# Reordering of the side work of the second layer: gate products between input products, the two silus together, skip products ahead of the norm

**Profile.** One profiled execution on the slowest core, in us unless ns is written; L12 is line 12 of the kernel. 1 busy time (PEld: TensorE's weight loads), 2 busy tenths in 40 slices (PEclk: granted clock), 3 DMA queues, 4 the chain that ended last, 5 costly groups with the idle time before them and its releaser, 6 DMA issues.

```text
span 4480.6 us, 80902 instructions
## 1 busy us (share of the span) xinstructions
PE 4244.2 (95%) x31358; PEld 3461.6 (77%) x31358; DVE 4059.0 (91%) x3943; ACT 3941.2 (88%) x6176; POOL 3821.8 (85%) x1533
## 2 busy tenths in 40 slices
PE   9999899899899999999999999999999999999998
PEld 5458788788788864468888888888888888888887
DVE  6669999999999977669999999999999999999996
ACT  4569999999999964479989999999999999999995
POOL 3349999899899973259999999999999999999996
PEclk9999999999999999999999999999999999999999
DMA  4012122121121211032232422422422423323221
GB/s 166 1 30 65 61 66 65 53 64 64 53 64 66 64 65 41 1 60 69 94 69 80 82 67 78 82 70 81 87 70 74 79 78 93 65 75 69 72 82 40
DMA packets 241389, 303.33 MB, mean 68 GB/s; under 512 B 116448, under 2 KB 175712, under 8 KB 241008
## 3 DMA queue, kind: packets, MB, share of 16 engines
q1 hardware_dynamic: 241008, 298.15, 23.9%
HBM read 289.84 MB, written 8.26 MB: 67 GB/s over the span
## 4 chain that ended last, share of the span: by engine, by line
PE 41%; ACT 38%; DVE 13%; issue 5%; POOL 3%; DMA 0%; DVEq 0%; SPq 0%; POOLq 0%; ACTq 0%
PE psum L1137 11%; PE psum L1121 10%; ACT weights_c L1744 10%; PE psum L850 8%; ACT work L1765 7%; ACT work L1744 6%; DVE work L2255 6%; ACT weights_c L1765 6%; PE psum L1243 5%; DVE weights_c L2255 3%; PE psum L1118 2%; ACT L1461 2%; ACT modulation L1744 2%; POOL work L2678 1%; PE psum L1326 1%
## 5 line engine op out<-in xcount | busy, mean ns | idle before, releaser
L2678 POOL TENSOR_TENSOR work<-work,weights_a 128x2048 f32<-128x2048 f32 x512 | 1980.7, 3881 | 36.7 <-DVE work L2255 34.2
L2255 DVE TENSOR_TENSOR_SCAN work<-weights_c,psum 128x512 f32<-128x512 f32 x1316 | 1507.2, 1202 | 55.9 <-PE psum L1121 39.1
L1137 PE MATMUL psum<-ident,work 128*128 128x128 f32 x8192 | 1232.7, 274 | 13.1 <-POOL work L2678 12.6
L2678 POOL TENSOR_TENSOR weights_c<-weights_c,weights_a 128x2048 f32<-128x2048 f32 x256 | 990.7, 3879 | 13.8 <-DVE weights_c L2255 12.4
L1121 PE MATMUL psum<-ident,work 128*128 128x128 f32 x5464 | 952.4, 277 | 44.8 <-DVE weights_c L2255 13.3
L1137 PEld LDWEIGHTS psum<-ident,work 128*128 128x128 f32 x8192 | 963.8, 142 | 19.6 <-POOL work L2678 19.1
L1744 ACT ACTIVATE work<-work,decay 128x504 f32<-128x504 f32 x1172 | 819.0, 709 | 46.8 <-DVE weights_c L2255 25.6
L1121 PEld LDWEIGHTS psum<-ident,work 128*128 128x128 f32 x5464 | 659.6, 142 | 237.2 <-issue 130.6
L1121 PE MATMUL psum<-ident,weights_c 128*128 128x128 f32 x4432 | 782.6, 278 | 47.8 <-DVE work L2255 28.0
L2255 DVE TENSOR_TENSOR_SCAN weights_c<-work,psum 128x512 f32<-128x512 f32 x586 | 677.5, 1202 | 23.5 <-PE psum L1121 21.4
L2255 DVE TENSOR_TENSOR_SCAN work<-work,psum 128x512 f32<-128x512 f32 x586 | 675.9, 1201 | 25.2 <-PE psum L1121 16.9
(11 more groups left out here) (230 smaller groups left out, 6198.3 us busy)
## 6 DMA issues: line engine op xcount, KB each, us to landing
weights_a<-c_rows SPq DMA_DIRECT2D x384, 512.0 KB, 3.7
work<-b_diagonals SPq DMA_DIRECT2D x240, 128.0 KB, 2.4
weights_c<-b_diagonals SPq DMA_DIRECT2D x112, 128.0 KB, 2.5
b_diagonals<-weights_c SPq DMA_DIRECT2D x1, 4096.0 KB, 18.2
weights_c<-in_L_cond_fwd_in_w SPq DMA_DIRECT2D x8, 512.0 KB, 5.4
weights_c<-in_L_cond_fwd_xproj_w SPq DMA_DIRECT2D x4, 1024.0 KB, 7.0
weights_c<-in_L_cond_bwd_in_w SPq DMA_DIRECT2D x8, 512.0 KB, 5.3
weights_c<-in_L_cond_bwd_xproj_w SPq DMA_DIRECT2D x4, 1024.0 KB, 7.1
```

The lines of the kernel that those rows point to most:

```text
L1137: last = nc.tensor.matmul(PS[:, i, k * P:(k + 1) * P], flat[:, at:at + P], IDENT[:, :], start=begins and k == 0, stop=ends and k == DC - 1 ...
L2255: v.tensor_tensor_scan(buf["ring"][s % RING][:, along, j], buf["decay"][q % DECAYS[l]][:, along], PS[:, 4 + q % LOOKAHEAD, along], 0.0, AL ...
L2678: g.tensor_tensor(state, state, row.unsqueeze(2).broadcast_to([P, T, DC]), ALU.mult).then_inc(ss["prod_ready"], 1)
```

**Timings so far.**

- time, median of 3: 4480.66 us (4478.26 to 4488.74)
- profiled execution, its own time: 4482.45 us
- its span: 4480.6 us
- PE busy: 4244.2 us (95%)
- VectorE (DVE) busy: 4059.0 us (91%)
- ScalarE (ACT) busy: 3941.2 us (88%)
- GpSimd (POOL) busy: 3821.8 us (85%)
- chain that ended last: PE 41%, ACT 38%, DVE 13%, issue 5%, POOL 3%

**Computes.**

```python
def _mamba(h, ...):
    x, z = jnp.split(h @ in_proj_W, 2, axis=-1)
    x = _silu(conv_of_4_taps(x) + conv_b)
    xdbl = x @ x_proj_W
    dt = softplus(xdbl[..., :16] @ dt_proj_W + dt_proj_b)
    # hst = hst * exp(dt * A) + dt * B * x ;  y = hst . C   over 64 positions, 32 states
    return (ys + Dp * x) * _silu(z) @ out_proj_W

h = _ln(x, norm1_w, norm1_b) * (1 + s1) + sh1
x = x + g1 * (_mamba(h) + flip(_mamba(flip(h))))
h = _ln(x, norm2_w, norm2_b) * (1 + s2) + sh2
return x + g2 * ((_silu(h @ w1) * (h @ w2)) @ w3)
```

**Change tried.**

- Runs 3 and 5: the products gate1 and gate2 move from ahead of the variance of the norm to behind the input products in0 and in1, with their copies on ScalarE. The jobs behind gate0 (variance, in0, ...) come at earlier step numbers; in0, in1 and in2 lie further apart; in3 and what follows stays where it was.
- Runs 3 and 5: the silu of the gate, which had a table load ahead of it and one behind it, is done inside the pair of table loads of the silu of x, behind the copy of in3.
- Run 1: both skip products are done at steps 4 and 8, ahead of the norm's scaling; before, the first came between `scaled` and `h`, and the second behind `h`. In runs 3 and 5 they stay.

```diff
--- before.py
+++ after.py
@@ -150,13 +150,15 @@
     if r == RUNS:
         jobs += [("var", KC, 10)]
     if gated:
-        jobs += [(f"gate{j}", KC, 3) for j in range(HIDDEN1)]
+        jobs += [(f"gate{j}", KC, 3) for j in range(1 if first else HIDDEN1)]
     if r < RUNS and norms:
         jobs += [("var", KC, 3 if tail or gated and not first else 16)]
     if gated and not first:
         jobs += [(f"up{j}", KC, 3) for j in range(HIDDEN1)]
     if first:
-        jobs += [(f"in{j}", KC, 7 if r < 0 else 10) for j in range(DC - 1)] + [("in3", KC, 15 if gated else 12), ("bc", DC, 3)]
+        for j in range(DC - 1):
+            jobs += [(f"in{j}", KC, 7 if r < 0 else 10)] + ([(f"gate{j + 1}", KC, 3)] if gated and j < HIDDEN1 - 1 else [])
+        jobs += [("in3", KC, 15 if gated else 12), ("bc", DC, 3)]
         jobs += [(f"up{j}", KC, 3) for j in range(HIDDEN1)] if gated else []
     if head:
         jobs += [(f"dt{j}", 1, 4) for j in range(DC)]
@@ -229,14 +231,14 @@
         if norms:
             a += ["square"] if not (first and gated) else []
             v += ["mean", "normed"]
-            g += ["scaled", "skip0", "h", "skip1"] if r % 2 else ["scaled", "h"]
+            g += ["skip0", "skip1", "scaled", "h"] if r == 1 else ["scaled", "skip0", "h", "skip1"] if r % 2 else ["scaled", "h"]
         if head and r % 2 == 0:
             a += ["bc"]
         if r == RUNS:
             a += ["var", "rstd"]
         ups = [f"up{j}" for j in range(HIDDEN1)] if gated else []
         if gated:
-            a += ["gate0", "square", "gate1", "gate2"] if first else [f"gate{j}" for j in range(HIDDEN1)] + ["silu_g"]
+            a += ["gate0", "square"] if first else [f"gate{j}" for j in range(HIDDEN1)] + ["silu_g"]
         if not first:
             v += ups
         if r < RUNS and norms:
@@ -247,7 +249,11 @@
             g += [f"back{j}_{i}" for j in range(DC) for i in (2, 3)] if r >= 0 else []
             taps = [f"{n}{j}" for j in range(DC) for n in ("raw", "near", "far")] if r >= 0 else []
             a += [] if r >= 0 else [f"{n}{j}" for j in range(DC) for n in ("base", "mirror")]
-            a += (["silu_g"] if gated else []) + taps[:9] + ["silu_x"] + taps[9:] + ["bc"]
+            if gated:
+                taps[6:6], taps[3:3] = ["gate2"], ["gate1"]
+                a += taps[:11] + ["silu_x", taps[11], "silu_g"] + taps[12:] + ["bc"]
+            else:
+                a += taps[:9] + ["silu_x"] + taps[9:] + ["bc"]
         if head:
             a += ["softplus"]
             v += [f"dt{j}" for j in range(DC)]
@@ -924,7 +930,7 @@
                         yield from low_rank()
                     if r < RUNS:
                         if gated:
-                            for j in range(HIDDEN1):
+                            for j in range(1 if norm1 else HIDDEN1):
                                 yield from product(f"gate{j}", [by("act", f"gate{j}")], chunk(WM1["w1"], j), h2,
                                                    first(lambda: made("pool", f"h@{r - 1}")))
                         if norms:
@@ -944,6 +950,8 @@
                         for j in range(DC):
                             yield from product(f"in{j}", [by("act", f"raw{j}") if r >= 0 else by("dve", f"back{j}_3")], chunk(W1["inp"], j), h,
                                                first(lambda: h_made(r)))
+                            if gated and j < HIDDEN1 - 1:
+                                yield from product(f"gate{j + 1}", [by("act", f"gate{j + 1}")], chunk(WM1["w1"], j + 1), h2)
                         yield from low_rank()
                         if gated:
                             yield from up()
@@ -1580,6 +1588,12 @@
                             act.wait_ge(crow_out[1], 16 * (r + 1))
                         f(XDBL[0:80, :], bank["bc"][0:80, :], ACT.Copy).then_inc(done("bc"), 1)
 
+                    def last_input():
+                        raw(DC - 1)
+                        if gated:
+                            made("act", f"gate{HIDDEN1 - 1}@{r}")
+                            f(SG1(r), SG1(r), ACT.Silu).then_inc(done("silu_g"), 1)
+
                     def added():
                         act.wait_ge(ss["skip_added"], r + 1)
                         made("pool" if r >= 2 else "dve", f"back3_3@{r - 1}")
@@ -1597,11 +1611,14 @@
                         yield from low_rank()
                     if r == RUNS:
                         yield from deviation(r, plan, bank["var"], done)
+                    def gate_copied(j):
+                        yield plan.read(f"gate{j}", 0 if norm1 else 2)
+                        made("pe", f"gate{j}@{r}")
+                        f(SG1(r)[:, j, :], bank[f"gate{j}"], ACT.Copy).then_inc(done(f"gate{j}"), 1)
+
                     if gated:
-                        for j in range(HIDDEN1):
-                            yield plan.read(f"gate{j}", 0 if norm1 else 2)
-                            made("pe", f"gate{j}@{r}")
-                            f(SG1(r)[:, j, :], bank[f"gate{j}"], ACT.Copy).then_inc(done(f"gate{j}"), 1)
+                        for j in range(1 if norm1 else HIDDEN1):
+                            yield from gate_copied(j)
                             if norm1 and j == 0:
                                 yield from square(r, plan, done)
                         if not norm1:
@@ -1609,11 +1626,11 @@
                     if r < RUNS and norms:
                         yield from deviation(r, plan, bank["var"], done)
                     if norm1:
-                        if gated:
-                            yield from gate(r, SG1(r), plan.read("var", 4), "gate2", "silu_g", done)
                         for j in range(DC if r < 0 else DC - 1):
                             yield from bases(j) if r < 0 else taps(j)
-                        yield from silu_x(plan.read("in3", 7), XS1, convolved, (lambda: raw(DC - 1)) if r >= 0 else None)
+                            if gated and j < HIDDEN1 - 1:
+                                yield from gate_copied(j + 1)
+                        yield from silu_x(plan.read("in3", 7), XS1, convolved, last_input if r >= 0 else None)
                         if r >= 0:
                             yield from taps(DC - 1)
                         yield from low_rank()
@@ -2588,9 +2605,12 @@
                     if 0 <= r < RUNS and r % 2 == 0:
                         yield from skip(r, done)
                     if norm1:
+                        if r == 1:
+                            yield from skip(r, done)
                         yield from norm(r, plan, done, 2 if head else 4, H, nb, f"z3@{r - 1}" if r > 0 else None,
-                                        between=skip(r, done, (0,), 13))
-                        yield from skip(r, done, (1,), 17)
+                                        between=skip(r, done, (0,), 13) if r > 1 else ())
+                        if r > 1:
+                            yield from skip(r, done, (1,), 17)
                     if ends:
                         yield from norm(r, plan, done, 3, H1B, nb, f"up2@{r - 1}" if r >= 4 else None)
                     if r % 2 and head and r >= 0:
```

**Estimate beforehand.** VectorE and ScalarE were taken as both nearly full, stalls costing only where they stop the one behind. Gains of 2 us (runs 3 and 5) and 2.5 us (run 1) gave 4480.7 - 4.5 = 4476 us, range 4467 to 4484 us.

**After the run.** The kernel now needs 0.55% more time.

The changed kernel takes 4510.89 us (median of 4 runs, 4500.51 to 4514.13), the kernel before, on the same chip, 4482.37 us (median of 4). The ratio is 1.0055, with a 95% interval of 1.0044 to 1.0067 (the two medians alone give 1.0064): slower by 20 to 30 us.

The account below looks back on a forecast made before the run.

Parts of the forecast that it names:

- The stall of 1.51 us at the silu of the gate goes.: Runs 3 and 5: the silu holds ScalarE 4.05 us, VectorE loses 1.51 us of it; that stall goes.
- Most of the 1.49 us of the silu comes back behind the silu of x.: Runs 3 and 5: the moved silu's 1.49 us mostly return where VectorE already waits 2.01 us for late-scaled inputs.
- ScalarE less behind, worth some 1 us a run.: Runs 3 and 5, start of the convolution: without the three instructions ScalarE is less behind, worth some 1 us.
- The early normalisation waits some 2 us for GpSimd's scaling, partly hidden.: Runs 3 and 5: variance about six steps earlier, so VectorE's normalisation can wait for GpSimd's scaling, estimated 2 us, part hidden.
- strongest way to a slower kernel: Runs 3 and 5: normalisation waits 4 us each, GpSimd's side work costs as long again; 16 us, about 4494 us; slower 0.05.
- Run 1 gains 2.5 us, with little in place of the skip product.: Run 1, ahead of VectorE's convolution: second skip product 2.06 us and issue gap 0.63 us go; some 2.5 us gained.

Follow-up runs that it names:

- run 3: Not a follow-up kernel: one of the layer's eight runs, touched by the change; its softplus-to-softplus stretch took 198.40 us before and 210.44 us after.

**Why the prediction was wrong.**

The forecast was 4476 us, no change that counts. The kernel took 4511 us against 4482 us before, by the ratio 0.55% more. The layer works in eight runs, and ahead of each convolution stands the norm: a mean, a square (ScalarE), a variance (TensorE), GpSimd's scaling (`scaled`) and its result `h`, from which TensorE makes the input products in0 to in3. Beside this side work, every step has a scan on VectorE, and every fourth step GpSimd multiplies a finished state. The loss is measured below in stretches: the time from one softplus of ScalarE to the next, one stretch for each of the runs 1 to 6. The stretches over runs 3 and 5 grew from 198.40 and 198.36 us to 210.44 and 212.11 us, 25.8 us together; no other grew by more than 0.11 us.

**The main cause** is the place of GpSimd's second skip product in runs 3 and 5. The skip products are D times x, in two halves; VectorE's convolution overwrites x, so it waits for both. The change puts the input products in0 and in1 six and three steps earlier, and the convolution starts at step 23 in place of 29, while the skip products stayed at steps 13 and 21, one between `scaled` and `h`, one behind `h`. VectorE then stood 6.98 us (run 3) and 8.70 us (run 5) at the start of the convolution for the second skip product, and TensorE's in0, waiting for `h`, cost it 2.48 and 1.75 us more. With the skip products of these runs moved ahead of the norm too, and nothing else changed, both waits went, the kernel took 1.0010 of the time of before instead of 1.0055, and the two stretches got 21.4 us shorter of the 25.8 us that they had lost. Even so it is no faster than the kernel before.

The early steps are not the whole reason for the wait. In the kernel before the second skip product was done only 0.7 us (run 3) and 1.6 us (run 5) before the convolution began, so GpSimd was already all but the limit there, hidden by stalls of VectorE ahead of it. With variance and inputs put back at their old steps and the rest of the change kept, VectorE still waited 3.83 and 2.84 us for that product; that kernel took 4511 us, as TensorE got new waits in it for the one PSUM bank that all side products share (5.80 and 5.41 us in run 3).

**What remains** with the skip products moved is 1.76 and 2.61 us in the two stretches. How it divides is open. The silu alone, tried on the kernel before, lengthened them by 1.51 and 0.55 us, but part of that was a wait for the second skip product (1.04 and 1.65 us), which isn't there once the skip products come first. The other candidate is TensorE's wait for ScalarE's square ahead of the variance, behind which VectorE lost 4.05 and 5.35 us. Its net cost wasn't shown by itself: moving the variance back a few steps removed it, but moved `h` behind another product of a state, and the stretches got 4.0 and 3.3 us longer. All of these are sizes at which a single trace of each kernel decides little.

The steps of the prediction:

- *The stall of 1.51 us at the silu of the gate goes.* Right, in the changed kernel and with the silu alone.
- *Most of the 1.49 us of the silu comes back behind the silu of x.* Right in place and close in size: 3.39 us of wait in place of 2.01 + 0.33 us, so 1.05 us more.
- *ScalarE less behind, worth some 1 us a run.* Not borne out. With the silu alone the convolution came sooner and waited 1.04 us for the second skip product; the stall at the silu had covered that wait. Joining the silus was forecast as a small gain and cost 2.1 us over runs 3 and 5 together.
- *The early normalisation waits some 2 us for GpSimd's scaling, partly hidden.* This is the step that failed: it was the only price set on the earlier side work of runs 3 and 5, and the one wait that it names didn't occur (in the changed kernel the normalisation of runs 3 and 5 didn't wait at all, held back already by the wait for the square). Three other waits came in each run: the variance for the square (VectorE lost 4.05 and 5.35 us behind it), in0 for `h` (2.48 and 1.75 us), and above all the convolution for the second skip product (6.98 and 8.70 us). The prediction did name that last wait in run 1, and put it at nothing in runs 3 and 5 without a reason. As the strongest way to a slower kernel it had 16 us for GpSimd holding things back; the two stretches lost 25.8 us.
- *Run 1 gains 2.5 us, with little in place of the skip product.* Right in direction, wrong in size: 0.62 us (the stretch over run 1 took 202.33 us before, and also with the silu alone changed, 202.34 us; with the skip products of run 1 ahead it took 201.63 to 201.71 us in four kernels, and in a fifth, where TensorE's clock fell, 205.53 us). The 2.88 us wait of the convolution went, but with two products of 2 us ahead of `scaled`, the normalisation waited 2.05 us for it, where it had waited 0.27 us before.

How the 6.98 us could have been read beforehand: GpSimd does side work only between products of states, and there is one such product in four steps. The second skip product is placed at step 21, so it comes behind the product of the state with scans 20 to 23. The convolution moved from step 29 to step 23. Between the end of scan 23 and the convolution there now lie, on GpSimd, the scaling of a fourth chunk, the product of the state and the skip product. In the kernel before they took 1.03, 3.83 and 2.14 us, 6.93 us from start to end; in the changed kernel 1.04 + 3.83 + 2.00 = 6.87 us, even with GpSimd idle when the scan ends.

**What to carry to other kernels.**

Moving a job earlier in a plan is a change to every wait that it has: list its operands, and for each the step at which its maker issues it, on an engine that may serve side work only every so many steps. A stall that disappears may only uncover the next one, so price a removed stall by what the next instruction waits for, not by its length. And compare stretches between two landmarks of an untouched kind: between the kernels before and after, three untouched stretches agreed within 0.11 us, while whole executions of one kernel spread by 3 to 14 us. Take more than one trace where the difference is small, as a stretch can also catch a fall of the clock (below).

**What the hardware showed that was not expected.**

**Short waits can cost TensorE its clock.** Windows of the changed kernel in run 3 (PE, PEld, DVE, ACT, POOL busy, granted clock as a share, DMA):

```profile
core 0: us, PE busy (x) PEld busy (x) DVE busy (x) ACT busy (x) POOL busy (x), PEclk, DMA share, GB/s
812.00:818.00 6.00, 3.62 (x30) 2.83 (x27) 5.80 (x6) 6.00 (x11) 6.00 (x4) 1.00 0.25 87
818.00:822.00 4.00, 4.00 (x12) 2.67 (x13) 1.22 (x1) 1.99 (x4) 4.00 (x2) 0.58 0.10 32
822.00:830.00 8.00, 3.11 (x25) 2.54 (x23) 1.51 (x3) 0.87 (x2) 6.38 (x3) 0.93 0.21 68
830.00:834.00 4.00, 2.66 (x11) 2.29 (x12) 3.93 (x6) 2.04 (x3) 0.00 (x0) 0.50 0.00 0
834.00:838.00 4.00, 3.84 (x18) 3.44 (x17) 4.00 (x5) 2.26 (x4) 1.08 (x2) 0.50 0.00 0
```

The 2.4 GHz level is granted at 812 to 818 us. Behind TensorE's wait of 2.36 us (for `h`) it is 0.58 at 818 to 822 us, and behind that of 5.56 us (for the convolution) it is at half, 1.2 GHz, for the whole of 830 to 838 us, and three transposes into PSUM take 0.85 us in place of 0.49 us. VectorE was still busy for 7.93 of these 8 us, so this fall cost little itself. Nor does every such wait bring one: in run 3 of the kernel before TensorE waited 2.03 us ahead of 822.63 us, and the granted clock stayed at 1.00. The Trainium skill, "TensorE: Matmul & The Clock Gate", section "What's actually happening", gives these two levels and an idle engine as the reason for the lower one; the trace agrees on the levels, with granted clocks of 0.50 and 1.00, and shows idle time ahead of both falls.

What such a drop costs could be read once by chance. Run 1 has the same instructions in the changed kernel and in the one whose variance and input products of runs 3 and 5 were put back at their old steps, but in the latter the clock fell in the middle of run 1's convolution (first table; the second is the changed kernel):

```profile
core 0: us, PE busy (x) PEld busy (x) DVE busy (x) ACT busy (x) POOL busy (x), PEclk, DMA share, GB/s
500.00:510.00 10.00, 8.09 (x61) 6.55 (x59) 9.36 (x12) 8.30 (x14) 9.83 (x5) 1.00 0.17 57
510.00:515.00 5.00, 4.13 (x19) 4.16 (x20) 4.82 (x5) 4.18 (x7) 2.69 (x3) 0.51 0.27 105
515.00:520.00 5.00, 5.00 (x28) 4.00 (x27) 2.79 (x3) 4.07 (x7) 4.83 (x3) 0.81 0.03 8
```

```profile
core 0: us, PE busy (x) PEld busy (x) DVE busy (x) ACT busy (x) POOL busy (x), PEclk, DMA share, GB/s
500.00:510.00 10.00, 7.22 (x58) 6.25 (x57) 9.58 (x12) 7.65 (x13) 9.15 (x5) 1.00 0.05 15
510.00:515.00 5.00, 5.00 (x38) 4.28 (x37) 5.00 (x6) 4.93 (x9) 3.60 (x2) 1.00 0.29 108
515.00:520.00 5.00, 4.21 (x34) 3.56 (x32) 4.92 (x7) 4.72 (x8) 4.83 (x4) 1.00 0.09 26
```

VectorE had only 2.79 us of work in 515 to 520 us, where it had 4.92, and the stretch over run 1 took 205.53 us in place of 201.71 us (201.63 to 201.64 us in three more kernels with the same run 1). Ahead of the drop TensorE had waited 1.27 and 1.51 us for VectorE's scans, but it had waited the same 1.27 and 1.51 us at the same place of the changed kernel, where the clock stayed at 1.00. So the waits alone don't decide it. Whether the clock falls in such a place may differ from execution to execution, and that may be part of the spread of the whole times; neither was tried.

**A pair of table loads around one silu costs its sum and no more.** In the kernel before, a load, the silu of the gate and a load took 1.28 + 1.49 + 1.28 us and the next exp began 4.09 us after the start of the first load; in the changed kernel the same two loads enclose two silus and a copy, and no gap between these instructions is longer than 0.03 us.
